# One head's rows normalised at a time, masks on one engine, and the output base on ScalarE

## The diff under test

Rows: `xn` and the 1354-row `xnT` go; each head loads its 171 rows (`HROWS`), normalises them in the middle of the head before, has TensorE turn them after row tile 6, and splits them. The inverse root is a power by GpSimd with one Newton step by VectorE, in place of ScalarE's Sqrt. Weight chunks and projections are reordered, so that a projection pair needs only two chunks. Masks: VectorE compares and adds; ScalarE's scaling and GpSimd's addition go. The residual's first scaling (`acc`) and the output base move from VectorE to ScalarE, the base from after the block gates to right after the gates' exponential. Block 0 of the experts uses a copied W1 part as the others do. GpSimd's loop over expert pieces is unrolled.

```diff
-            sp.dma_start(xn[:, 0:TP, :], x[0:TP * P, :].rearrange("(t p) d -> p t d", p=P)).then_inc(s["x_loaded0"], 16)
...
+            def rows_in(h):
+                if h > 0:
+                    sp.wait_ge(s["xT_done"], h)
+                r0 = N // 8 * h
+                for t, k in HROWS:
+                    sp.dma_start(xh[0:k, t, :], x[r0 + t * P:r0 + t * P + k, :]).then_inc(s["x_loaded"], 16)
+            rows_in(0)
             for c in range(12):
-                w, ft, half = (Wk, Wq, Wv)[c // 4], c // 2 % 2, c % 2
+                w, ft, half = (Wk, Wq, Wv)[c // 4], c % 2, c // 2 % 2
...
             for h in range(H - 1):
                 for t in range(T):
                     turn(h, t)
+                    if t == 8 and h < H - 2:
+                        rows_in(h + 2)
...
-            sp.wait_ge(s["base_ready"], 1)
+            sp.wait_ge(s["base_ready"], T)
             for rows, view in token_rows(out, acc[:, :, :]):
                 sp.dma_start(rows, view).then_inc(s["base_stored"], 16)
             for e in range(5, E):
...
+            def rows_guess(h):
+                pool.wait_ge(s["xvar_done"], h + 1)
+                gp.tensor_tensor(xrstd[:], xvar[:], minus_half[:], ALU.pow).then_inc(s["guess_done"], 1)
...
-            for t in range(T):
-                pool.wait_ge(s["masks_scaled"], t + 1)
-                gp.tensor_tensor(bias[:, t, :], bias[:, t, :], masked[t % 2], ALU.add).then_inc(s["masks_ready"], 1)
...
+            def rows_hi(h):
+                act.wait_ge(s["xT_done"], h + 1)
+                copy(xnT[:, 0, :, 0:HR], xT_ps, S_X).then_inc(s["xT_hi"], 1)
...
                 for t in range(1, T if last else T - 1):
                     probs(h, t)
                     probs_hi(h, t)
-                    if first and t + 2 < T:
-                        bias_scaled(t + 2)
+                    if first and t == 2:
+                        act.wait_ge(s["xp_loaded"], 32)
+                        copy(acc[:, :, :], acc[:, :, :], S_ACC).then_inc(s["acc_done"], 1)
+                    if t == 6 and not last:
+                        rows_hi(h + 1)
...
             A.activation(act_dummy[:, 2:3], zero[:], ACT.Gelu)
+            act.wait_ge(s["base_scale_ready"], 1)
+            act.wait_ge(s["base_bias_ready"], 1)
+            for t in range(T):
+                A.activation(acc[:, t, :], acc[:, t, :], ACT.Identity, bias=col(base_bias, t), scale=col(base_scale, t)).then_inc(s["base_ready"], 1)
...
+            def rows_var(h):
+                dve.wait_ge(s["x_loaded"], 32 * (h + 1))
+                for t, k in HROWS:
+                    V.bn_stats(xstats[0:k, t, :], xh[0:k, t, :]).then_inc(s["stats_done"], 1)
...
+            def rows_scale(h):
+                dve.wait_ge(s["guess_done"], h + 1)
+                V.tensor_tensor(xhalf[:], xrstd[:], xrstd[:], ALU.mult).then_inc(s["square_done"], 1)
...
+            def rows_normal(h):
+                for t, k in HROWS:
+                    V.tensor_scalar(xh[0:k, t, :], xh[0:k, t, :], xmeanvar[0:k, t, 0:1], xrstd[0:k, t:t + 1], ALU.subtract, ALU.mult
...
+            def rows_lo(h):
+                dve.wait_ge(s["xT_hi"], h + 1)
+                V.scalar_tensor_tensor(xnT[:, 1, :, 0:HR], xT_ps, S_X, xnT[:, 0, :, 0:HR], ALU.mult, ALU.subtract).then_inc(s["xT_lo"], 1)
...
                 V.tensor_scalar(masked[t % 2], bias[:, t, :], 0.0, S_LOGIT * MASKED, ALU.is_equal, ALU.mult).then_inc(s["masks_made"], 1)
+                dve.wait_ge(s["masks_made"], t + 1)
+                V.scalar_tensor_tensor(bias[:, t, :], bias[:, t, :], S_LOGIT / HALF, masked[t % 2], ALU.mult, ALU.add).then_inc(s["masks_ready"], 1)
...
                 if first:
                     mask_part(2)
-                    dve.wait_ge(s["xp_loaded"], 32)
-                    V.tensor_scalar(acc[:, :, :], acc[:, :, :], S_ACC, None, ALU.mult).then_inc(s["acc_done"], 1)
...
+                    if t == 3 and not last:
+                        rows_var(h + 1)
+                    if t == 5 and not last:
+                        rows_scale(h + 1)
+                        rows_normal(h + 1)
...
+                    if t == 6 and not last:
+                        rows_lo(h + 1)
...
+            V.tensor_scalar(base_scale[:], rstd[:], 1.0 / S_ACC, None, ALU.add).then_inc(s["base_scale_ready"], 1)
+            V.scalar_tensor_tensor(base_bias[:], meanvar[:, :, 0], -1.0, rstd[:], ALU.mult, ALU.mult).then_inc(s["base_bias_ready"], 1)
...
+            w1_low(0, 0, e[0])
             x_parts(0)
...
-            V.scalar_tensor_tensor(acc[:, :, :], acc[:, :, :], 1.0 / S_ACC, yn, ALU.mult, ALU.add).then_inc(s["base_ready"], 1)
...
+            def rows_turned(h):
+                for t, k in HROWS:
+                    pe.wait_ge(s["xn_ready"], 2 * h + t + 1)
+                    for ft in range(DT):
+                        last = M.transpose(xT_ps[:, ft, t * P:t * P + k], xh[0:k, t, ft * P:(ft + 1) * P], ident[0:k, 0:k])
...
-                w, dst_dt, half = (wk_s, wq_s, wv_s)[k // 4], k // 2 % 2, k % 2
-                if first and k % 4 == 0:
-                    pe.wait_ge(s["w_lo"], k + 3)
-                    pe.wait_ge(s["w_lo_pool"], 1)
+                w, dst_dt, half = (wk_s, wq_s, wv_s)[k // 4], k % 2, k // 2 % 2
+                if k == 0:
+                    pe.wait_ge(s["xT_lo"], h + 1)
+                if first and k % 2 == 0:
+                    pe.wait_ge(s["w_lo"], k + 2)
...
                 for t in range(1, T):
                     scores(h, t)
                     if t >= LAG:
                         attend(h, t - LAG)
+                    if t == 6 and h < H - 1:
+                        pe.wait_ge(s["logits_done"], T * h + 7)
+                        rows_turned(h + 1)
```

More of the change, by code:

```diff
@@ L44 @@
 QW = NP
+HR = N // 8 + 2
+HROWS = ((0, P), (1, HR - P))
+XW = 176
 CH = [(0, 512), (512, 512), (1024, N - 1024)]
-PG = [(0, 4), (4, 3), (7, T - 7)]
+PG = [(0, 3), (3, 4), (7, T - 7)]
 XR, YR = 4, 4
@@ L107, in build @@
         norm = sb("norm", [P, 1], F32)
+        xstats = sb("xstats", [P, 2, 6], F32)
+        xmeanvar = sb("xmeanvar", [P, 2, 2], F32)
+        xvar = sb("xvar", [P, 2], F32)
+        xrstd = sb("xrstd", [P, 2], F32)
+        xhalf = sb("xhalf", [P, 2], F32)
+        minus_half = sb("minus_half", [P, 2], F32)
         stats = sb("stats", [P, T, 6], F32)
@@ L111, in build @@
         rstd = sb("rstd", [P, T], F32)
+        base_scale = sb("base_scale", [P, T], F32)
+        base_bias = sb("base_bias", [P, T], F32)
         m = Map(arena)
@@ L116, in build @@
         wk_s, wq_s, wv_s = wqkv
-        xnT = m.take(2 * DT * NP, F16).rearrange("p (s f n) -> p s f n", s=2, f=DT)
+        xnT = m.take(2 * DT * XW, F16).rearrange("p (s f n) -> p s f n", s=2, f=DT)
+        xh = m.take(2 * D, F32).rearrange("p (t d) -> p t d", d=D)
         kT = m.take(2 * DT * QW, F16).rearrange("p (s f n) -> p s f n", s=2, f=DT)
-        at_q = m.at
         qT = m.take(2 * DT * QW, F16).rearrange("p (s f n) -> p s f n", s=2, f=DT)
-        m2 = Map(arena)
-        m2.at = at_q
-        xn = m2.take(T * D, F32).rearrange("p (t d) -> p t d", d=D)
         v_or_probT = m.take(2 * DT * QW, F16)
@@ L224, in build @@
         S_BANK = (0, 3)
+        xT_ps = ps[:, 2, 0:DT * HR].rearrange("p (f n) -> p f n", f=DT)
         O_BANK = (6, 7)
@@ L267, in class_out @@
         def class_out(k, j):
-            first = CLASS_N[4 * (k % 2) + 2 * (j // 2)]
+            half = k // 2 % 2
+            first = CLASS_N[4 * half + 2 * (j // 2)]
             at = first * (j % 2)
-            return ps[:, PAIR[k] + j // 2, at:at + CLASS_N[4 * (k % 2) + j]]
+            return ps[:, PAIR[k] + j // 2, at:at + CLASS_N[4 * half + j]]
         def group_io(k, part):
@@ L430, in _ @@
             gp.memset(zero[:], 0.0).then_inc(s["consts_ready"], 1)
-            gp.memset(prow[:, :, N:NP], 0.0).then_inc(s["prob_pad"], 1)
[L433 to L438, removed]
+            def rows_guess(h):
+                pool.wait_ge(s["xvar_done"], h + 1)
+                gp.tensor_tensor(xrstd[:], xvar[:], minus_half[:], ALU.pow).then_inc(s["guess_done"], 1)
+            gp.memset(minus_half[:], -0.5).then_inc(s["half_set"], 1)
+            pool.wait_ge(s["half_set"], 1)
+            gp.memset(prow[:, :, N:NP], 0.0).then_inc(s["prob_pad"], 1)
+            gp.memset(qT[:, :, :, N:QW], 0.0).then_inc(s["pads_ready"], 1)
+            gp.memset(vT[:, :, :, N:QW], 0.0).then_inc(s["pads_ready"], 1)
+            rows_guess(0)
+            pool.wait_ge(s["w_lo"], ROOM)
             gp.memset(bias[:, T - 1, :], 0.0).then_inc(s["tail_zero"], 1)
-            for t in range(T):
-                pool.wait_ge(s["masks_scaled"], t + 1)
-                gp.tensor_tensor(bias[:, t, :], bias[:, t, :], masked[t % 2], ALU.add).then_inc(s["masks_ready"], 1)
+            rows_guess(1)
             pool.wait_ge(s["masks_ready"], T)
@@ L446, in _, with split_piece @@
             gp.memset(pool_credit[:], 0.0).then_inc(s["stage_free"], 2)
```

(153 more changed lines are left out.)

47 lines of the change are left out of this document (20 added, 27 removed).

## What the kernel has to compute

```python
x = x + gnn(layernorm(x), adj)
x = x + ffn(layernorm(x))

# gnn: the heads are cut by a plain reshape, so head h reads only rows 169h to 169h + 170 of x
q = (x @ Wq).reshape(h, n, d); k = (x @ Wk).reshape(h, n, d); v = (x @ Wv).reshape(h, n, d)
a = einsum('hnd,hmd->hnm', q, k) * d ** -0.5 + 2 * adj
a = where(adj == 0, 0, softmax(where(adj == 0, -1e6, a)))
out = einsum('hnm,hmd->hnd', a, v).transpose(1, 0, 2).reshape(n, h * d) @ Wout

# ffn: top 2 of 8 experts of each row, gelu(x W1 + b1) W2 + b2, mixed by the softmax of the two gates
```

## Baseline

| What | us |
|---|---|
| Time, median of 3 runs (lowest, highest) | 1115.15 (1114.16, 1116.09) |
| The profiled execution: time / span | 1113.82 / 1112.1 |
| TensorE busy in the span | 1037.1 (93%) |
| VectorE / ScalarE / GpSimd busy | 685.8 / 457.4 / 350.7 |
| TensorE's idle time before its turns of the rows (L1012) | 18.6 |
| VectorE busy between 80 and 130 us (head 0) | 48.4 of 50 |
| Issue to landing of a gather (L493), min / median / max | 2.8 / 3.0 / 11.7 |

### Profiler output for the unedited kernel

One profiled execution on the slowest core, in us unless ns is written; L12 is line 12 of the kernel. 1 busy time (PEld: TensorE's weight loads), 2 busy tenths in 40 slices (PEclk: granted clock), 3 DMA queues, 4 the chain that ended last, 5 costly groups with the idle time before them and its releaser, 6 DMA issues.

```text
span 1112.1 us, 24682 instructions
## 1 busy us (share of the span) xinstructions
PE 1037.1 (93%) x9736; PEld 829.6 (75%) x9737; DVE 685.8 (62%) x1193; ACT 457.4 (41%) x690; POOL 350.7 (32%) x228
## 2 busy tenths in 40 slices
PE   2899899999999999999999999999999957999996
PEld 1866696779678967886788679767967746899895
DVE  6869855655555466546654654565456677667774
ACT  4545534443444244434433433354344452344332
POOL 2225436024511442063215322522230003354442
PEclk9999999999999999999999999999999977999998
DMA  7825554664576456726762765377547597532222
GB/s 281 312 45 108 99 131 105 147 124 113 135 139 115 137 117 124 160 88 130 143 139 77 147 147 117 108 138 143 119 123 123 102 313 294 169 58 44 46 44 25
DMA packets 287335, 145.34 MB, mean 131 GB/s; under 512 B 256442, under 2 KB 276130, under 8 KB 286092
## 3 DMA queue, kind: packets, MB, share of 16 engines
q1 hardware_dynamic: 277068, 119.64, 47.2%
q0 software_dynamic: 10176, 24.39, 8.3%
HBM read 56.94 MB, written 23.61 MB: 72 GB/s over the span
## 4 chain that ended last, share of the span: by engine, by line
PE 76%; DVE 4%; DMA 3%; ACT 2%; issue 1%; POOLq 0%; POOL 0%; DVEq 0%; SPq 0%; ACTq 0%
PE ps L1002 50%; PE ps L1087 17%; PE ps L1091 8%; DVE arena L698 1%; ACT arena L522 1%; DMA arena<-arena 1%; DMA arena<-yn_rows_dram,arena 1%; ACT arena L546 1%; DVE arena L745 1%; DMA out_dram<-acc 1%; PE ps L1170 0%; DMA out_dram<-arena 0%; PE ps L1162 0%; DVE arena L711 0%; DVE acc L981 0%
## 5 line engine op out<-in xcount | busy, mean ns | idle before, releaser
L1002 PE MATMUL ps<-arena 128*128 128x169 f16 (+7 forms) x6570 | 715.1, 269 | 30.9 <-DVE arena L745 12.4
L1002 PEld LDWEIGHTS ps<-arena 128*128 128x128 f16 (+1 forms) x6570 | 530.9, 99 | 196.7 <-issue 26.3
L546 ACT ACTIVATE arena<-arena,shift 128x1354 f32<-128x1354 f32 x88 | 125.5, 1426 | 255.0 <-DVE arena L711 192.5
L1087 PE MATMUL ps<-arena 128*128 128x256 f16 (+1 forms) x1936 | 225.9, 273 | 2.0 <-DMA arena<-arena 1.3
L698 DVE CUSTOM_DVE_ANT_0 arena<-ps,arena 128x1354 f32<-128x1354 f32 x88 | 137.9, 1567 | 139.5 <-PE ps L1002 102.4
L1087 PEld LDWEIGHTS ps<-arena 128*128 128x128 f16 (+1 forms) x1936 | 188.6, 98 | 28.5 <-DVE acc L721 2.9
L453 POOL TENSOR_TENSOR arena<-arena,wscale 128x1024 f32<-128x1024 f32 x32 | 62.0, 1936 | 429.7 <-DMA arena<-in_L_ffn_W_dram 359.5
L522 ACT ACTIVATE arena<-arena 128x1354 f16<-128x1354 f32 (+3 forms) x131 | 152.7, 1176 | 82.6 <-DMA arena<-arena 65.0
L745 DVE SCALAR_TENSOR_TENSOR arena<-ps,arena 128x678 f16<-128x678 f32 (+3 forms) x120 | 108.4, 915 | 119.9 <-ACT arena L522 119.9
L711 DVE TENSOR_TENSOR arena<-arena 128x1354 f16<-128x1354 f32 x88 | 151.0, 1716 | 47.1 <-DMA arena<-arena 41.2
L522 ACT ACTIVATE arena<-ps 128x678 f16<-128x678 f32 (+4 forms) x137 | 102.0, 752 | 178.3 <-PE ps L1002 173.2
(11 more groups left out here) (132 smaller groups left out, 335.4 us busy)
## 6 DMA issues: line engine op xcount, KB each, us to landing
arena<-in_L_ffn_W_dram SPq DMA_DIRECT2D x32, 512.0 KB, 4.2
w_split_dram<-arena POOLq DMA_DIRECT2D x32, 512.0 KB, 4.4
arena<-w_split_dram SPq DMA_DIRECT2D x8, 2048.0 KB, 13.1
arena<-in_adj_dram SPq DMA_DIRECT2D x1, 4062.0 KB, 13.9
arena<-arena SPq DMA_TRANSPOSE x176, 3.7
arena<-in_L_gnn_Wk_dram SPq DMA_DIRECT2D x4, 512.0 KB, 8.9
arena<-in_L_gnn_Wq_dram SPq DMA_DIRECT2D x4, 512.0 KB, 12.1
arena<-in_L_gnn_Wv_dram SPq DMA_DIRECT2D x4, 512.0 KB, 15.0
```

Source lines behind the costliest of these rows:

```text
L546: A.activation(prob[:, 0:N], logits, ACT.Exp, bias=shift[:], scale=1.0 / HALF, accum_out=col(sums, t)).then_inc(s["exp_done"], 1)
L1002: last = M.matmul(dst, lhs(a), rhs(b), start=start and n == 0, stop=stop and n == 2)
L1087: last = M.matmul(out_ps, probT[0:k, i % 2, 0, c * P:(c + 1) * P], vo[0:k, b, c, :], start=c == 0 and b == 0, stop=False)
```

## Forecast, written ahead of the run

The prediction took TensorE to bound the kernel, with gains only where it idles. Its terms: 1115 - 13 (start) + 5 (turns) + 4 (tail) = 1111 us; as the start might give more, it took 1109, range 1096 to 1122.

## On the chip

The kernel now needs 2.3% less time.

The changed kernel takes 1091.05 us (median of 4 runs, 1087.42 to 1092.96) where the kernel before takes 1115.62 beside it: a ratio of 0.977, interval 0.975 to 0.980, or about 25 us less. The forecast was 1109, in a range of 1096 to 1122. The spans of the two profiles, 1112.1 and 1089.2 us, differ by 22.9 us, and the traces show where. The table sets the start of the same piece of work in both.

A forecast was written before the change was run, and what follows sets the result against it.

The forecast's parts named there:

- the sign: Whole kernel: the change was forecast to make it faster, with chance 0.60, against 0.26 for slower.
- the largest term: At the start: first projection about 16 us earlier, of which about 13 us were left after head 0.
- The first projection, forecast at 13 us, 16 earlier: At the start: with 171 rows and two weight chunks it begins near 13 us instead of 29.47.
- VectorE paces head 0 afterwards and takes 3 of the 16 us back, so 13 are left: Head 0: weight and group splits, the masks' second pass and the next head's rows fill VectorE, leaving about 13 us.
- Masks on VectorE alone cost it 0.8 us for the comparison instead of 2.0, and a second pass of 1.6: Head 0's masks, per tile: without GpSimd beside it the comparison falls to about 0.8 us; a 1.6 us pass is added.
- The heads lose 5 us to the turns and can win nothing: Seven heads: four more turns each on TensorE, 0.7 us a head, 5 us added; VectorE or ScalarE savings worth nothing.
- The tail loses 4 us: Between last head and experts: store and expert loads released 15 us earlier delay first gathers about 5 us, costing 4.
- The row of 11.73 us: Profile before: a gather beside such loads took 11.73 us, cited where the forecast let first gathers land 5 us late.
- The strongest way to the other side: First gather waits for the whole expert stream, some 17 us late; with 10 us won at start, about 1126 us.

## Afterwards

### Why the prediction was wrong

The prediction had the sign and the largest term, and missed the size: 1109 us forecast, 1091.05 measured against 1115.62. The main cause of the gain is that only 171 rows stand ahead of the first projection. With eleven tiles of rows prepared at the start again, the kernel took 1101.72 us, 11.9 more, and the first product with the values came 15.2 us later; all of the changed start wins 20 us at that point. Of what the forecast missed (its terms add up to 1111 us, and 1115 less the 22.9 us between the two traces is 1092), about 13 of 19 us lie in heads 1 to 7, 3 in the start with head 0, and 3 in the tail.

- **The first projection, forecast at 13 us, 16 earlier: right.** It starts at 11.82 us, 17.7 earlier.
- **VectorE paces head 0 afterwards and takes 3 of the 16 us back, so 13 are left: the right engine, the term a little small.** The start wins 20.0 us up to head 0's first product with the values; then 4.7 are given back. That is mainly one wait of 3.18 us for VectorE's row maximum ahead of head 1's turns, scores 1.7 us slower behind it, and 0.6 us of turns, less a 0.5 us wait that went. 15.3 us are left. With all work on later heads' rows left out the kernel took 1081.52 us, 9.1 less: this is the price of the other half of the idea. Of the 20 us at the start, 12 to 15 are the rows; the other 5 to 8 were not taken apart beyond some 0.8 us for ScalarE's order and 0.7 for the weights by pairs, both told below.
- **Masks on VectorE alone cost it 0.8 us for the comparison instead of 2.0, and a second pass of 1.6: both right, and one gain missed.** The comparison went to 0.86 us and the added pass takes 1.57; the subtraction of the probabilities also got 0.6 us a tile shorter, which the forecast did not have. With the masks on three engines again the sum of these operations in head 0 was the same within 3 us, and yet the kernel took 1095.48 us, 4.5 more. By the trace one of the slowed comparisons (3.71 us) fell ahead of head 1's turns, and TensorE's wait there was 7.22 us instead of 3.18.
- **The heads lose 5 us to the turns and can win nothing: the step that failed.** The turns were sized well: 0.57 us a head, near the 0.7 forecast. But the prediction held that TensorE is "busy nearly without a break" in the heads and that "the change can win only where TensorE is idle: at the start and between the last head and the experts", and so put the orders that the change moves inside the heads at nothing. From head 1's first projection to the routing 8.5 us were won. The trace before had a wait of 1.08 us in every head, ahead of the third product with Wout, for a bank of PSUM (the memory that TensorE writes to) that ScalarE drained only behind the first row tile's exponential; with the wait gone a head took about 1.25 us less. Seven of these are 8.8 us, and the waits of 2.3 and 0.3 us in head 1 and 0.9 of one in the last head went as well; 3.4 us of turns and a new wait of 0.6 us come off, which leaves 8.3 of the 8.5. With ScalarE's old order alone put back, a wait of 0.6 us a head came back and the kernel took 1095.04 us, 4.5 more. The changed sizes of the three products are left as the cause of the other 0.5 us a head by elimination, not by a run. Why the 2.3 us in head 1 went stays open: TensorE waited there for VectorE's row maximum, and the wait came back in none of the runs.
- **The tail loses 4 us: direction right at its start, size too large.** The first gather lands 5.87 us after its issue instead of 3.3, and TensorE starts the experts 2.6 us later by this. A stall of 1.3 us that a later gather caused before is gone. By the end of the span the loss is 0.9 us, but the experts' part behind the first turn differed by 3 us between runs with the same code, so only the 2.6 us are sure: in all seven traces with the base on ScalarE, TensorE waits 6.4 to 7.1 us for the first gather, against 4.0 before. That the store and loads beside it slow this gather is argued from the DMA share under it (1.05, and 0.49 before), and was not tried. The row of 11.73 us that the prediction took as the price of such loads was of a gather issued right behind GpSimd's first addition to the output, so the loads were not its only company.
- **The strongest way to the other side, a gather that waits for the whole stream of loads: it did not happen.** The gather landed at 906.6 us while the stream ran on at over 420 GB/s until about 920 us. The Trainium skill, on the page "DMA: Bandwidth & Descriptors", section "Queues, rings and completion order", says that an engine takes turns between its queues a packet at a time; the trace agrees, for the gather, on a queue of its own, landed after 5.87 us and the stream took some 14 us more.

The diff shows one more thing that might be taken for a main cause and is not: the weights by pairs. With waits for four chunks and VectorE's and ScalarE's splits placed as before the change, the kernel took 1092.19 us, the same within the intervals. No run put back the base, the first scaling of the residual, the inverse root or GpSimd's share of the weight splits, so what each of these is worth is not shown.

### What to carry to other kernels

An engine that is 93% busy still has waits that recur: list its waits inside the repeating stage, multiply by the number of repeats, and see which of them each reordering in the diff touches, before calling the stage free of gain. Here 1.08 us in each of eight heads, which cost about 1.25 each, were 10 us. Prepare ahead of the first matmul only what that matmul reads, and price the rest where it goes: here the later heads' rows took 9 us back. A wait and the order of the work that it waits for belong together: waiting for four weight chunks at a time cost 12 us while they were split two at a time between the projections, and 2.5 us, within the intervals, when they were split up front.

### What the runs showed of the hardware

VectorE stood still beside GpSimd. With the masks on three engines, a mask comparison that takes 0.85 us alone took 3.71, ending 0.73 us after GpSimd's addition did (86.20 + 3.87 = 90.07 us; 87.09 + 3.71 = 90.80 us):

```profile
86.20 3.87 POOL L465 TENSOR_TENSOR arena<-arena 128x1354 f32<-128x1354 f32 x1 [3.46 <-ACT arena L556]
87.09 3.71 DVE L795 TENSOR_SCALAR arena<-arena 128x1354 f32<-128x1354 f32 x1
```

The Trainium skill, on the page "SBUF — State Buffer", section "SBUF: two separate sides", calls the port pair that the two share an exclusive lock: of a GpSimd instruction and a VectorE one that needs the pair, whichever starts first has it for its whole length, and the other blocks. The trace agrees, for 3.71 us is the rest of the addition (2.98) and a comparison of 0.85 within 0.15.

TensorE's short pause cost more than its length. In head 0 of the changed kernel, after the 3.18 us in which it waited for VectorE's row maximum (and 0.6 us of turns), the granted clock (the share of full speed in the window, before the last two columns) was 0.65 from 89.2 to 92.0 us and 0.71 to 94.5, so part of this ran at the 1.2 GHz level. The scores there took 5.29 us instead of 3.59. In the kernel without later heads' rows, which has no wait there, the granted clock was 1.00 and the scores took 3.59:

```profile
85.40:88.60 3.20, 0.02 (x2) 0.01 (x1) 3.06 (x9) 0.00 (x0) 0.00 (x0) 1.00 0.68 126
88.60:89.20 0.60, 0.60 (x4) 0.39 (x4) 0.60 (x2) 0.00 (x0) 0.00 (x0) 1.00 0.00 0
89.20:92.00 2.80, 2.80 (x11) 1.17 (x10) 2.77 (x3) 1.66 (x3) 0.00 (x0) 0.65 0.21 41
92.00:94.50 2.50, 2.50 (x13) 1.20 (x11) 1.89 (x5) 1.54 (x2) 0.00 (x0) 0.71 0.54 99
```

Such a drop does not follow every time. Ahead of its last 24 products TensorE waits 2.35 us in the changed kernel and in all six of the experiments, which have the same code there. The products took 4.38 us in the changed kernel, at a granted clock of 0.63, and 2.81 us at 1.00 in the one with ScalarE's old order. These are the rows of the timeline and of the windows, in that order:

```profile
1076.61 4.38 PE L1064 MATMUL ps<-arena 128*128 x24 [2.35 <-DVE arena L1008]
1076.61:1081.00 4.39, 4.38 (x24) 3.12 (x24) 0.78 (x2) 0.00 (x0) 1.18 (x1) 0.63 0.26 30
```

```profile
1080.96 2.81 PE L1063 MATMUL ps<-arena 128*128 x24 [2.35 <-DVE arena L1007]
1080.96:1083.80 2.84, 2.81 (x24) 2.26 (x24) 0.79 (x2) 0.00 (x0) 1.18 (x1) 1.00 0.39 43
```

The executions of the same code so differ by 1.6 us here alone, which is more than the 0.9 us by which the changed kernel's tail is longer.
